# A token mixer's end stage: values times Wp behind the probabilities, gate steps ahead of the maxima

### What is the reference?

```python
h = tokens(x)                          # 36 patches and a class token, then 77 of txt
h = h + out_proj(scan_forward(LN(h)) + scan_backward(LN(h)))
                                       # 384 inner channels, 16 states, over 114 steps
x = LN(h)
gate = softmax(relu(x @ Wg1 + bg1) @ Wg2 + bg2)        # 3 experts
top_w = softmax(top2(gate))            # w_e: top_w for the two best, 0 for the third
q, k = split(x @ Wqk + bqk)            # 3 heads of 64; expert 0: 3-tap conv on q
for e in range(3):
    ve = x @ Wv[e] + bv[e]             # 64 columns
    p = softmax(masked(q_e @ k_e.T / 8))               # 114 x 114
    y_e = p @ ve
out = h + concat(y_e * w_e) @ Wp + bp                  # 192 x 192
```

### What was edited?

`wvo` is gone: TensorE no longer forms it and ScalarE no longer copies it. `Wv` and `Wp` are loaded as they are (`wv` 97 x 384, `wp` 128 x 384, for `wvp` of 64 x 1158). The values are 192 columns for all experts together; probabilities times values give the heads transposed (`att`, two copies out of PSUM for each batch), and two products with `wp` for each half of the output follow. Five 128x512 products in BF16 on the `warm` tile stand before the first transposes of probabilities. GpSimd makes 47 of the 48 `hc` units in place of 46. On VectorE the gate steps up to `gm2` stand ahead of the first maximum, the comparisons between the two maxima, and reciprocal, scaling and weighting go batch by batch behind the last gate step. ScalarE takes the gate's second exponential ahead of the numerators.

```diff
-ON_DVE = UNITS - 2
+ON_DVE = UNITS - 1
...
-PE_AT = {"x_proj": 3, "b_turn": 4, "dt_proj": 4, "dt_last": 5, "skip": (7, 15), "dtu": 10, "wvp": (14,)}
+PE_AT = {"x_proj": 3, "b_turn": 4, "dt_proj": 4, "dt_last": 5, "skip": (7, 15), "dtu": 10}
...
+LAST_FILL = 5
...
-        wvp = sb("wvp", [HD, E, 2 * (CP + 1) + C])
+        wv = sb("wv", [CP + 1, CK, E * HD])
+        wp = sb("wp", [128, 2, C])
...
-        wvo = sb("wvo", [CP + 1, E, CK, C])
-        vo = sb("vo", [T, B, E, C])
+        val = sb("val", [T, B, E * HD])
+        att = sb("att", [128, B, 2, T])
...
-        SCORES, VALUES, PROB_T, MIX = (0, 1), ((6, 7), (2, 5)), (4, 3), ((0, 6), (1, 2))
+        SCORES, VALUES, PROB_T, HEADS, MIX = (0, 1), (6, 2), (4, 3), (5, 7), ((0, 6), (1, 2))
...
-                    for dst, src in ((wvp, wvp_in), (wqk, wqk_in), (qc, qc_in), (mask, mask_in), (back, back_in)):
+                    for dst, src in ((wv, wv_in), (wp, wp_in), (wqk, wqk_in), (qc, qc_in), (mask, mask_in), (back, back_in)):
...
-            def value_weights(e, bk):
-
-                ac.wait_ge(s["wvp"], e + 1)
-                ac.activation(flat(wvo[:, e, :, :]), bank(bk, CP + 1, CK * C), ACT.Copy).then_inc(s["wvo"], 1)
...
-                if m in ACT_AT["wvo"]:
-
-                    value_weights(0, PREP)
-
...
-            value_weights(1, BU[ON_DVE % 4])
             ac.wait_ge(s["back0"], 1)
             ac.activation(turned_back(zs[:])[:, :, 0, :], bank(BACK[0], 128, DK * T).rearrange("p (i t) -> p i t", t=T),
                           ACT.Copy).then_inc(s["yg0"], 1)
-            value_weights(2, BU[(ON_DVE + 1) % 4])
...
-            numerators(0)
             ac.wait_ge(s["gm2"], 1)
             ac.activation(gate[:, 4, :, :], gate[:, 3, :, :], ACT.Exp).then_inc(s["gex"], 1)
+            numerators(0)
             numerators(1)
             ac.wait_ge(s["vp"], 1)
-            ac.activation(flat(vo[:, 0, 0:2, :]), bank(VALUES[0][0], T, 2 * C), ACT.Copy).then_inc(s["vo0"], 1)
-            ac.activation(vo[:, 0, 2, :], bank(VALUES[0][1], T, C), ACT.Copy).then_inc(s["vo0"], 1)
+            ac.activation(val[:, 0, :], bank(VALUES[0], T, E * HD), ACT.Copy).then_inc(s["val0"], 1)
             for b in range(B):
                 ac.wait_ge(s["ptp"], b + 1)
                 ac.activation(flat(probT[:, b, :, :]), bank(PROB_T[b], T, E * T), ACT.Copy).then_inc(s["pte"], 1)
+            for b in range(B):
+                ac.wait_ge(s["head"], 2 * b + 1)
+                ac.activation(att[0:HD, b, 1, :], bank(PROB_T[b], HD, T, E * T), ACT.Copy).then_inc(s["att2"], 1)
...
-            largest(0)
             done()
             flush(g)
-            largest(1)
             done()
             link(ve.tensor_reduce(gsm[:, 2, :], g, AX.X, ALU.max))
             ve.tensor_tensor(gate[:, 3, :, :], g, each(gsm[:, 2, :]), ALU.subtract).then_inc(s["gm2"], 1)
+            largest(0)
 
             for e, (a, ca, b_, cb_) in enumerate(((1, ALU.is_ge, 2, ALU.is_ge), (0, ALU.is_gt, 2, ALU.is_ge),
                                                   (0, ALU.is_gt, 1, ALU.is_gt))):
                 ve.tensor_tensor(gate[:, 6, :, e], g[:, :, e], g[:, :, a], ca).then_inc(s["small"], 1)
                 ve.tensor_tensor(gate[:, 7, :, e], g[:, :, e], g[:, :, b_], cb_).then_inc(s["small"], 1)
                 links[0] += 2
+            largest(1)
             done()
-            first(ve.tensor_tensor(keep, gate[:, 6, :, :], gate[:, 7, :, :], ALU.max))
-            ve.wait_ge(s["pe_"], E)
-            first(ve.reciprocal(rscl[:, 0, :], rsum[:, 0, :]))
-            done()
+            link(ve.tensor_tensor(keep, gate[:, 6, :, :], gate[:, 7, :, :], ALU.max))
             ve.wait_ge(s["gex"], 2)
             link(ve.tensor_tensor(keep, keep, gate[:, 4, :, :], ALU.mult))
-            first(ve.tensor_reduce(gsm[:, 3, :], keep, AX.X, ALU.add))
-            first(ve.tensor_tensor(rscl[:, 0, :], rscl[:, 0, :], keep[:, 0, :], ALU.mult))
-            done()
+            link(ve.tensor_reduce(gsm[:, 3, :], keep, AX.X, ALU.add))
             link(ve.reciprocal(gsm[:, 3, :], gsm[:, 3, :]))
-            first(ve.tensor_tensor(rscl[:, 0, :], rscl[:, 0, :], gsm[:, 3, 0:1].to_broadcast([T, E]), ALU.mult))
             first(ve.tensor_tensor(wexp[:], keep, each(gsm[:, 3, :]), ALU.mult))
-            ve.wait_ge(s["pe_"], E * B)
-            first(ve.reciprocal(rscl[:, 1, :], rsum[:, 1, :]))
-            done()
 
             def weighted(b):
 
@@ -801,13 +785,16 @@
                                  rscl[:, b, :].rearrange("p (e o) -> p e o", o=1).to_broadcast([T, E, T]), ALU.mult)\
                   .then_inc(s["pn"], 1)
 
-            first(ve.tensor_tensor(rscl[:, 1, :], rscl[:, 1, :], wexp[:, 1, :], ALU.mult))
-            weighted(0)
-            done()
-            weighted(1)
+            for b in range(B):
+                ve.wait_ge(s["pe_"], E * (b + 1))
+                link(ve.reciprocal(rscl[:, b, :], rsum[:, b, :]))
+                link(ve.tensor_tensor(rscl[:, b, :], rscl[:, b, :], wexp[:, b, :], ALU.mult))
+                weighted(b)
             ve.wait_ge(s["vp"], 2)
-            ve.tensor_copy(flat(vo[:, 1, 0:2, :]), bank(VALUES[1][0], T, 2 * C)).then_inc(s["vo1"], 1)
-            ve.tensor_copy(vo[:, 1, 2, :], bank(VALUES[1][1], T, C)).then_inc(s["vo1"], 1)
+            ve.tensor_copy(val[:, 1, :], bank(VALUES[1], T, E * HD)).then_inc(s["val1"], 1)
+            for b in range(B):
+                ve.wait_ge(s["head"], 2 * b + 2)
+                ve.tensor_copy(att[:, b, 0, :], bank(HEADS[b], 128, T)).then_inc(s["att01"], 1)
...
-            def value_weights(e, bk):
-
-                for k in range(CK):
-                    last = mm(bank(bk, CP + 1, C, k * C), wvp[:, e, k * (CP + 1):(k + 1) * (CP + 1)],
-                              wvp[:, e, 2 * (CP + 1):], True, True)
-                last.then_inc(s["wvp"], 1)
...
-                if m in PE_AT["wvp"]:
-
-                    pe.wait_ge(s["ld_tail"], 96)
-                    pe.wait_ge(s["dTd"], 1)
-                    value_weights(0, PREP)
...
                 if k < ON_DVE:
                     pe.wait_ge(s["hc"], times(k))
                 else:
-                    pe.wait_ge(s["hs"], k + 1)
-                    value_weights(1 + k - ON_DVE, BU[k % 4])
                     pe.wait_ge(s["hc_last"], k - ON_DVE + 1)
                 last = add(k)
...
+            pe.wait_ge(s["ld_tail"], 112)
             project(0, 0, CP, (0,))
             variance("O", VAR)
             project(0, 0, CP, (1,))
             project(1, CP, 128)
-            pe.wait_ge(s["wvo"], E)
...
-            def value(b, e):
-
-                o = bank(VALUES[b][0], T, C, e * C) if e < 2 else bank(VALUES[b][1], T, C)
+            def values(b):
+
                 for k in range(CK):
-                    last = mm(o, xnO[:, k, b * T:(b + 1) * T], wvo[:, e, k, :], k == 0, k == CK - 1)
-                if e == E - 1:
-                    last.then_inc(s["vp"], 1)
+                    last = mm(bank(VALUES[b], T, E * HD), xnO[:, k, b * T:(b + 1) * T], wv[:, k, :], k == 0, k == CK - 1)
+                last.then_inc(s["vp"], 1)
...
-            value(0, 0)
             pe.wait_ge(s["sc1"], B)
             pe.wait_ge(s["qke"], 4)
             pe.wait_ge(s["q0"], 3)
             for b in range(B):
                 scores(2, b, qk2[:, 0, :], qk2[:, 1, :])
                 scores(0, b, q0, qk01[0:HD, 1, :]).then_inc(s["sc"], 1)
-            value(0, 1)
-            value(0, 2)
-            for e in range(E):
-                value(1, e)
+            for b in range(B):
+                values(b)
...
             def residual(b):
 
-                pe.wait_ge(s["vo%d" % b], 2)
+                pe.wait_ge(s["val%d" % b], 1)
                 pe.wait_ge(s["pe_"], E * (b + 1))
                 for m in range(CK):
                     mm(bank(MIX[b][m], CP, T), back[:, m, :], cenO[:, m, b * T:(b + 1) * T], True, True)
 
+            def heads(b):
+
+                pe.wait_ge(s["pte"], b + 1)
+                mm(bank(PROB_T[b], HD, T, E * T), val[:, b, 2 * HD:3 * HD], probT[:, b, 2, :], True, True).then_inc(s["head"], 1)
+                for e in range(2):
+                    last = mm(ps[HD * e:HD * (e + 1), HEADS[b], 0:T], val[:, b, HD * e:HD * (e + 1)], probT[:, b, e, :],
+                              True, True)
+                last.then_inc(s["head"], 1)
+
             def mix(b):
 
-                pe.wait_ge(s["pte"], b + 1)
+                pe.wait_ge(s["att2"], b + 1)
+                pe.wait_ge(s["att01"], b + 1)
                 for m in range(CK):
-                    for e in range(E):
-                        last = mm(bank(MIX[b][m], CP, T), vo[:, b, e, m * CP:(m + 1) * CP], probT[:, b, e, :],
-                                  False, True, skip_group_check=True)
-                    last.then_inc(s["mix"], 1)
-
+                    col = slice(m * CP, (m + 1) * CP)
```

(22 more changed lines are left out.)

### What did one profiled run look like?

One profiled execution on the slowest core, in us unless ns is written; L12 is line 12 of the kernel. 1 busy time (PEld: TensorE's weight loads), 2 busy tenths in 40 slices (PEclk: granted clock), 3 DMA queues, 4 the chain that ended last, 5 costly groups with the idle time before them and its releaser, 6 DMA issues.

```text
span 121.7 us, 1923 instructions; the slowest of 8 cores (118.6 to 121.7 us)
## 1 busy us (share of the span) xinstructions
PE 107.6 (88%) x680; PEld 77.4 (64%) x680; DVE 80.4 (66%) x141; ACT 70.6 (58%) x178; POOL 66.1 (54%) x60
## 2 busy tenths in 40 slices
PE   5978999885499999989839999999999898999992
PEld 2375984772237566657428576767557678768991
DVE  0003257768986616999994889688988953266941
ACT  4001378885996069999968995998000012582830
POOL 8200933410789363699999498679889910030000
PEclk9999999999855599999995999999999999999999
DMA  3989000189860002880000000000000000000001
GB/s 102 172 228 230 24 0 0 21 175 183 226 269 3 0 5 45 197 345 32 0 0 0 5 3 0 0 0 0 5 0 0 0 0 0 5 3 3 0 12 46
DMA packets 3480, 7.11 MB, mean 58 GB/s; under 512 B 1567, under 2 KB 2273, under 8 KB 3214
## 3 DMA queue, kind: packets, MB, share of 16 engines
q1 hardware_dynamic: 3470, 6.99, 23.1%
HBM read 6.78 MB, written 0.20 MB: 57 GB/s over the span
## 4 chain that ended last, share of the span: by engine, by line
PE 76%; DVE 9%; DMA 5%; issue 3%; POOL 1%; ACT 1%; SPq 1%; DVEq 0%; ACTq 0%; POOLq 0%
PE ps L819 73%; DMA early<-in_wtok 5%; DVE hs L649 3%; PE ps L879 2%; POOL hc L336 1%; DVE dtu L682 1%; DVE dtu L631 1%; DVE dt L627 1%; PE ps L1121 1%; DVE spr L616 1%; DVE zT L697 0%; PE ps L1047 0%; ACT g L519 0%; DVE spr L620 0%; ACT rstd L364 0%
## 5 line engine op out<-in xcount | busy, mean ns | idle before, releaser
L649 DVE TENSOR_TENSOR_SCAN hs<-dA,ps 128x456 f32<-128x456 f32 x48 | 49.8, 1087 | 11.9 <-ACT dA L381 7.8
L336 POOL TENSOR_TENSOR hc<-hs,cbc 128x912 f32<-128x912 f32 (+1 forms) x25 | 45.4, 1827 | 12.1 <-DVE hs L649 10.7
L381 ACT ACTIVATE dA<-dt,negA 128x226 f32<-128x226 f32 x96 | 37.3, 472 | 0.9 <-DVE dt L627 0.5
L819 PE MATMUL ps<-D,early 57*128 57x228 f32 x192 | 31.1, 425 | 4.6 <-DVE hs L649 3.3
L819 PE MATMUL ps<-c,hc 128*114 128x128 f32 x192 | 28.0, 291 | 0.5 <-DVE hs L649 0.3
L819 PEld LDWEIGHTS ps<-c,hc 128*114 128x114 f32 x192 | 21.8, 141 | 7.6 <-issue 6.0
L819 PEld LDWEIGHTS ps<-D,early 57*128 57x128 f32 x192 | 16.5, 202 | 14.9 <-DVE hs L649 7.2
L319 POOL TENSOR_TENSOR D<-eye,bT 128x456 f32<-128x456 f32 x8 | 9.8, 1231 | 8.2 <-DVE hs L649 6.5
L395 ACT ACTIVATE wvo<-ps 97x384 f32<-97x384 f32 x3 | 1.5, 489 | 14.6 <-PE ps L819 14.6
L294 POOL TENSOR_TENSOR D<-c 128x512 f32<-128x512 f32 x3 | 3.1, 1039 | 8.2 <-DMA c<-in_c 8.2
L413 ACT ACTIVATE sq<-cenA 96x228 f32<-96x228 f32 x2 | 0.8, 392 | 9.7 <-DVE cenA L572 9.7
(11 more groups left out here) (161 smaller groups left out, 141.9 us busy)
## 6 DMA issues: line engine op xcount, KB each, us to landing
cbc<-c_rows SPq DMA_DIRECT2D x2, 1368.0 KB, 10.6
cbc<-c_rows SPq DMA_DIRECT2D x2, 456.0 KB, 6.3
early<-in_wtok SPq DMA_DIRECT2D x2, 288.0 KB, 4.7
win<-in_win SPq DMA_DIRECT2D x2, 288.0 KB, 8.0
wqk<-in_wqk SPq DMA_DIRECT2D x1, 312.0 KB
wvp<-in_wvp SPq DMA_DIRECT2D x1, 289.5 KB
wout<-in_wout SPq DMA_DIRECT2D x1, 288.0 KB, 8.4
c<-in_c SPq DMA_DIRECT2D x1, 262.0 KB, 8.0
```

Source lines behind the costliest of these rows:

```text
L336: gp.tensor_tensor(o.rearrange("p (b n t) -> p b n t", b=n, t=T), x.rearrange("p (b n t) -> p b n t", b=n, t=T), c, ALU.mult).then_inc(s[" ...
L381: ac.activation(dst[:, n, :, lo:hi], bt(dt[:, d, i, :])[:, :, lo:hi], ACT.Exp, scale=negA[:, d, i, q * STATES + n:q * STATES + n + 1]).the ...
L649: ve.tensor_tensor_scan(o, a, b_, 0.0, op0=ALU.mult, op1=ALU.add).then_inc(s["hs"], 1)
L819: return pe.matmul(o, w, x, start=start, stop=stop, **kw)
```

### How fast was the old version?

| What | Value |
|---|---|
| Time, median of 3 | 124.09 us (123.55 to 125.54) |
| The profiled execution's own time | 123.45 us |
| Its span, slowest core | 121.7 us (cores 118.6 to 121.7) |
| PE, PEld busy | 107.6 us, 77.4 us |
| DVE, ACT, POOL busy | 80.4 us, 70.6 us, 66.1 us |
| The chain that ended last | PE 76%, DVE 9%, DMA 5%, issue 3% |
| Mean granted clock of the cores | 0.943 to 0.957 |

### Faster or slower?

Change in run time: +0.77%.

| | before | after |
|---|---|---|
| Time, median of 21 runs | 123.67 us | 124.40 us |
| Ratio after / before | | 1.0077 (95%: 1.0049 to 1.0106) |
| Profiled execution's time | 123.45 us | 124.24 us |
| Spans of its cores | 118.6 to 121.7 us | 117.2 to 122.4 us |

The changed kernel is 0.8% slower, 0.95 us by the ratio and 0.73 by the medians, where 1.1 us less was forecast. Every ratio here leaves out executions in which the cores of one die were over 1% longer than those of the other at a lower clock, or which were over 1.5% above the kernel's fastest; the medians are of all.

What follows compares the result with a forecast made beforehand. The prediction took the last 25 us, a chain nearly all on TensorE behind the last scan, as what the change acts on: 124.1 less 1.1 us at the adds, nothing from the end stage behind the scores, gives 123.0 us, range 121.9 to 124.5.

Steps and rivals of the forecast that it cites:

- the added load and the larger transfers: Loads, some 55 KB larger, sit ahead of products that wait on scans, and cost nothing.
- The adds behind the last scan: Behind the last scan: 2 x 0.8 us off TensorE, one more hc on GpSimd; adds end near 99.4 for 100.54, 1.1 us gained.
- The scores and the weighting: End stage: scores 0.5 us earlier without the value product ahead; first weighting about 0.3 us earlier, second about even.
- the new order on VectorE: Gate chain and both maxima ahead of weighting: first maximum 0.15 us earlier, second 0.35 later; first weighting about 0.3 earlier.
- The mixing: Behind the weighting: 12 rows for heads and 16 for Wp replace 24, 4 more, 0.4 us, eating the 0.3 us gained.
- The prediction's way to slower: TensorE idle between fill and first transposes; 4 us tail at half clock, ending near 126 us; slower by over 2%: 0.06.

Runs made afterwards that it cites:

- the work put back: Changed kernel with four float32 97x192 products (two pairs, results unused) put on TensorE ahead of the last two adds: 125.49 us, ratio 1.0151 (1.0075 to 1.0226).

### Why was the prediction wrong?

**The main cause.** The changed kernel is slower because its loads of Wv and Wp make C late in the first scans, and the late C lengthens the time at half clock on many cores. The forecast was 123.0 us, 1.1 less; measured was 0.95 us more (ratio 1.0077, 1.0049 to 1.0106). The step that failed is the one that put the added load and the larger transfers at nothing, because they stand ahead of products that wait on scans. The loads of Wv and Wp stand on the sync engine's queue ahead of the first direction's C, which GpSimd's first product needs. One issue and 48 KB more (the forecast had 55) made the issues behind them stall, up to 2.2 us for one that took 0.43. C went out 2.5 us later behind the writing of its rows (6.2 us for 3.75, medians of the cores) and took 7.9 us to land for 6.6, where it had landed only 0.9 to 2.7 us ahead of its use. GpSimd waited 1.1 to 3.0 us for it on all eight cores, where it had waited on none. With these transfers alone put into the kernel before, its own packed weights loaded behind C, it took 125.71 us beside 123.97, each of its four runs longer than each of six. With the two loads issued behind C in the changed kernel it took 122.94, ratio 0.9886 (0.9733 to 1.0038), under the changed kernel's interval. The two differences of medians, +1.7 and -1.0, sum to +0.7, the difference of the medians that was measured; by the ratio the second is -1.4, so the sum is rough.

**What the late C did.** It shifted the scans, and it held TensorE back while it ran at half clock. With the transfers alone added to the kernel before, the half-clock stretch of the first scans got longer on seven of eight cores, 13.7 us for 10.2. On one of these the first to the fifth product of GpSimd took 12.4 us, on the eighth core 11.1; the fifth started at 48.9 us (median), where it starts at 46.3 in the kernel before. Six of the seven also have a short half-clock stretch near 64 us, which the kernel before has on one core of eight, and the changed one with the loads behind C on five: there the way from the fifth product to the last scan took 49.8 us in place of 48.2. Over all profiled executions 19 of 40 cores with C late had the longer stretch (one of eight in the changed kernel's own), and none of 24 with C on time. Under a mean clock of 0.938 were 5% of the cores before and 55% after. With the loads behind C none of 16 were. Since the slowest of eight cores is the time, this outweighs that cores of like clock got faster, by 1.1 us at full clock (118.2 for 119.3). The wait itself costs a full-clock core little in the changed kernel: such cores took 118.5 us with C on time (in the kernel before the transfers alone made it 120.0 for 119.3).

**The adds behind the last scan** (forecast: 1.1 us gained, from two value-weight pairs taken off TensorE). Right: the way from the last scan to the output projection went from 4.22 to 2.96 us, and the kernel before without the two pairs had full-clock cores 1.1 us shorter, ratio 0.9818 (0.9686 to 0.9949).

**The scores and the weighting** (forecast: scores 0.5 us earlier, the first weighting about 0.3 in all). The scores were right, 0.49 us. The weighting was sized too small: it started 0.9 us earlier, and the first transposes behind it came 0.93 us earlier (0.49 and another 0.44). That the new order on VectorE, not the values, would set the weighting was right: TensorE stood idle for 0.34 us until it came.

**The mixing** (forecast: four rows more, 0.4 us, eating the 0.3). Wrong in size: from the first transposes to the last copy it took 6.19 us for 4.34. 1.17 us of the 1.85 are the alternation between 128-row and 64-row products: with zeros to 128 rows the 16 took 1.81 us in place of 2.98. The other 0.7 us hold the 0.4 forecast; for the rest there is no run. The price per row was read from a group in which all rows had one shape. With the 1.26 and the 0.93 gained, the end stage came out 0.3 us shorter, where 1.1 was forecast.

The weight loads of one shape started 0.08 us apart and those at a change of shape 0.28; with one shape throughout nearly all started 0.10 us apart. The Trainium skill, TensorEngine Tiling (Array Packing), Key Properties, has it that a change of the tiling mode drains TensorE. The trace agrees in that each change costs time; that the drain is the reason was not tested apart.

**A gain that was left out.** The third value-weight pair, during the scans, cost time as well. From GpSimd's fifth product to the last scan's end, before, core 3 (timeline):

```profile
45.87 1.98 POOL L336 TENSOR_TENSOR hc<-hs,cbc 128x912 f32<-128x912 f32 x1 [1.52 <-DVE hs L649]
...
90.04 4.09 DVE L649 TENSOR_TENSOR_SCAN hs<-dA,ps 128x456 f32<-128x456 f32 x4 [0.43 <-issue]
```

and after, core 6:

```profile
45.55 1.98 POOL L338 TENSOR_TENSOR hc<-hs,cbc 128x912 f32<-128x912 f32 x1 [1.52 <-DVE hs L642]
```

From 45.87 to 94.13 are 48.26 us; after, the last scan ended at 93.18, 47.63 us later. It is so on every profiled core whose clock does not fall in between: 48.2 to 48.3 us on the 15 of kernels with that pair, 47.6 on the 20 of kernels without. No run took this pair out alone. These 0.6 us and the 0.3 of the end stage come near the 1.0 by the medians that is gained once C is on time. That the kernel with the loads behind C meets the forecast time (122.94 us for 123.0) is thus luck: a gain left out and a weighting sized too small stand against a mixing sized too small.

**The clock at the end.** The prediction's way to slower was half clock behind the fill. With the fill no core's clock fell there, except in its last 1 us; without the fill five of eight cores ended at half clock and the time was 125.76 us, ratio 1.0195. In the profiled execution of the changed kernel one core fell to half clock earlier, in the scores, and with 122.4 us it was the slowest of that execution. Two of eight did in the kernel with 128 rows throughout, and none of eight each in the kernel before, in it with the transfers alone, or in the changed one with the loads behind C or with the work put back. What makes a core do it is open, and so is how much of the 55% it makes up. It was not the main cause, since the transfers alone gave more than the whole loss without it.

### What carries over to other kernels?

A late weight that is "only" larger still has a place on a queue: look at what is issued behind it, and whether what it feeds has slack, before calling a transfer free; put loads that are needed last behind the transfer that is needed first. Price matrix products from rows whose neighbours have the same row count, and pad a 64-row product with zeros where it would alternate with 128-row ones. Where the slowest of eight cores is the time, read the share of cores at each mean clock beside the spans: here a wait of 1 to 3 us in a half-clock stretch moved half of the cores.

### What did the runs show of the hardware?

- Issues on the sync queue are not of fixed cost. Behind other large loads one took 2.2 us where it took 0.43 before, and behind the two C loads one took 5.6 to 9.6 on the eight cores. The kernel before has issues of 1.1 to 1.5 us on three cores too, and C was in time there. The Trainium skill, DMA: Bandwidth & Descriptors, Why a DMA increments its semaphore by 16 and not by 1, has it that one descriptor moves one contiguous run; by that rule the changed weights make 225 runs (97 and 128 rows) in place of 64, 161 more. The trace agrees in number: 1,514 packets for 1,352 from 15 to 60 us, 162 more. Whether bytes, runs or the number of issues make the stall wasn't tried.
- A change between 128-row and 64-row products cost 0.17 us more than a product of the same shape (a pair of rows 0.36 us in turn, 0.19 in one shape).
- TensorE idle for 1.4 us ahead of the last stage, in place of 0.34, was followed by half clock on five of eight cores, and the last 16 products took 5.06 us in place of 2.98.
